# Edge pass 3 of a two-layer graph network: its masked column sums move from TensorE to GpSimd

## What was changed

The mask `lead` is multiplied into both terms of the normalisation (scale and, through it, minus mean times scale), so that h is zero at edges that don't lead. The copy of the mask for TensorE (`lead_now`) is gone. The two products per step over the partitions (line 860) are replaced by one addition per step on GpSimd, in a new tile `acc` of 128 x 2 x 320, which is cleared ahead of e3's gathers. GpSimd adds step s - 8 behind the gathers of step s. Two products with ones, after the last step, sum `acc` over the partitions, and the statistics wait for those.

```diff
--- before.py
+++ after.py
@@ -266,7 +266,7 @@
         osb = sb("osb", [P, 2, 2, 2 * D])
         lead_f = sb("lead_f", [P, T])
         lead = sb("lead", [P, T])
-        lead_now = sb("lead_now", [P, 4, 2])
+        acc = sb("acc", [P, 2, 5 * C])
         g_sb = sb("g_sb", [P, 2, C + 1])
         z_sb = sb("z_sb", [P, 3, C])
         row_sb = sb("row_sb", [1, 5 * C])
@@ -356,10 +356,10 @@
         e2 = named("e2", "differences chain_m weighted up gram message")
         e2 |= after(e1, "own others eq sidx stats root norm relu turned ht merged add")
         e2_got, e2_out, tp_in = sems("e2_got", 4), sems("e2_out", 1), sems("tp_in", 2)
-        e3 = named("e3", "chain_p chain_l lead lead_now m_turned mt a_done a b b_turned bt o_done o summed")
+        e3 = named("e3", "chain_p chain_l lead acc m_turned mt a_done a b b_turned bt o_done o summed")
         e3 |= after(e2, "stats root norm relu turned ht")
         e3_got, eo_out, ex_out, msg_got = sems("e3_got", 4), sems("eo_out", 2), sems("ex_out", 4), sems("msg_got", 4)
-        fs = named("fs", "chain grams grams_end products z sums var root weights")
+        fs = named("fs", "chain grams grams_end whole products z sums var root weights")
         p2 = named("p2", "biased chain_a chain_b stats root norm relu turned ht y out")
         y_in, y_out = reused(x_in, G, XS), sems("y_out", 2)
         f = named("f", "chain rows")
@@ -524,10 +524,17 @@
             def e3_step(s):
                 if s.live():
                     gather(e3_got, s, 1, x1_tab, e3_free)
+                if s.live(8):
+                    done(pool, e3["o"], s, 8)
+                    done(pool, e3["summed"], s, 9)
+                    last = g.tensor_tensor(acc[:], acc[:], osb[:, s.slot(8, 2), :, 0:5 * C], ALU.add)
+                    last.then_inc(e3["summed"].sem, 1)
 
             pool.wait_ge(e3["relu"].sem, e3["relu"].base)
             all_landed(pool, e2_got, S, dmas=2)
-            run_written_out(S, 0, e3_step)
+            g.memset(acc[:], 0.0).then_inc(e3["acc"].sem, 1)
+            pool.wait_ge(e3["acc"].sem, 1)
+            run_written_out(S, 8, e3_step)
 
 
             def p2_step(s):
@@ -853,14 +860,6 @@
                     done(pe, e3["relu"], s, 2)
                     done(pe, e3["ht"], s, 3)
                     turn(h2[:, s.slot(2, 2), :, 1:ROW], bank[0], e3["turned"])
-                if s.live(6):
-                    done(pe, e3["o"], s, 6)
-                    done(pe, e3["lead_now"], s, 6)
-                    for i in range(2):
-                        last = mm(bank[7][0:1, 0:5 * C], lead_now[:, s.slot(6, 4), i:i + 1],
-                                  osb[:, s.slot(6, 2), i, 0:5 * C],
-                                  start=(s.k == 6 and i == 0), stop=(s.k == S + 5 and i == 1))
-                    last.then_inc(e3["summed"].sem, 1)
                 if s.live(4):
                     done(pe, e3["b"], s, 4)
                     done(pe, e3["bt"], s, 5)
@@ -885,11 +884,15 @@
                             last = mm(y, ht[:, s.slot(4, 4), at], sc_w[:, k, :], start=False, stop=True)
                     last.then_inc(e3["o_done"].sem, 1)
 
-            run(pe, S, 6, e3_step)
+            run(pe, S, 4, e3_step)
 
 
             mm(bank[4][:, 0:2 * P], zeros[:, 0:P], zeros[:, 0:2 * P], start=False, stop=True
                ).then_inc(fs["grams_end"].sem, 1)
+            pe.wait_ge(e3["summed"].sem, S)
+            for i in range(2):
+                last = mm(bank[7][0:1, 0:5 * C], ones[:, 0:1], acc[:, i, :], start=(i == 0), stop=(i == 1))
+            last.then_inc(fs["whole"].sem, 1)
             pe.wait_ge(fs["grams"].sem, 1)
             for i in range(2):
                 mm(bank[i][0:C, 0:C], g_sb[:, i, 1 - i:1 - i + C], sc_twice[:, i, :], start=True,
@@ -1270,7 +1273,7 @@
 
             def one_over(sm, a, n, s, d):
 
-                one = Chain(dve, sm["chain_b"], 1, s.at(d))
+                one = Chain(dve, sm["chain_b"], 2 if sm is e3 else 1, s.at(d))
                 done(dve, sm["root1" if sm is p1 else "root"], s, d)
                 one.mark(v.reciprocal(rs[:, 0, a, 0, 0:n], sd[:, 0, a, 0:n]))
                 return one
@@ -1512,10 +1515,10 @@
                 if s.live():
                     sums = edge_moments(e3, e3_got, s, 2)
                 if s.live(1):
+                    r = rs[:, 0, s.slot(1, 2), 0, 0:2]
+                    norm.wait()
+                    norm.mark(v.tensor_tensor(r, r, pair(lead, s, 1), ALU.mult))
                     minus_mean(e3, norm, s.slot(1, 2), 2)
-                if s.live(3):
-                    done(dve, e3["summed"], s, 7)
-                    v.tensor_copy(lead_now[:, s.slot(3, 4), :], pair(lead, s, 3)).then_inc(e3["lead_now"].sem, 1)
                 if s.live():
                     mean_variance(e3, sums, "stats", 0, s.slot(0, 2), 2)
                 if s.live(3):
@@ -1554,7 +1557,7 @@
             def statistics():
                 one = Chain(dve, fs["chain"])
                 dve.wait_ge(fs["grams_end"].sem, 1)
-                dve.wait_ge(e3["summed"].sem, S)
+                dve.wait_ge(fs["whole"].sem, 1)
                 v.tensor_copy(g_sb[:, 0, :], gram0[:, 0:C + 1])
                 v.tensor_copy(row_sb[:], bank[7][0:1, 0:5 * C])
                 v.tensor_copy(g_sb[:, 1, 0:C], gram1[:, 0:C]).then_inc(fs["grams"].sem, 1)
```

## What the kernel has to compute

```python
eps = 1e-5
h = relu(layernorm(x)); x = x + L0(src, dst, h)       # normalised sum over edges, x is 50000 x 256
h = relu(layernorm(x)); x = x + L1(h, ...)            # 12500 edges: src gathers, dst receives
# inside L1, with C = 64 and h0 | h1 the scalar and vector parts of h:
msg0 = segment_sum(m0e, rcv, n);  msg1 = segment_sum(m1e, rcv, n)
A0 = msg0 @ W_lin0;  A1 = einsum('ncx,cd->ndx', msg1, W_lin1)
vv = sum(A1 * A1, -1)
B0 = Wc0[:,0]*A0 + Wc0[:,1]*A0*A0 + Wc0[:,2]*vv + Wc0[:,3]*A0**3 + Wc0[:,4]*A0*vv
B1 = (Wc1[:,0] + Wc1[:,1]*A0 + Wc1[:,2]*A0*A0 + Wc1[:,3]*vv)[..., None] * A1
o0 = B0 @ WB0 + h0 @ Wsc0
o1 = einsum('ncx,cd->ndx', B1, WB1) + einsum('ncx,cd->ndx', h1, Wsc1)
mu = mean(o0, 0);  var = mean((o0 - mu)**2, 0)        # over all 50000 nodes
nrm1 = mean(sum(o1 * o1, -1) / 3, 0)
n0 = (o0 - mu) * rsqrt(var + eps) * gamma0 + beta0
n1 = o1 * (rsqrt(nrm1 + eps) * gamma1)
```

## Where the time went without the edit

| what | before |
|---|---|
| median of 3 runs, us | 2295.44 (2293.29 to 2296.96) |
| profiled execution, its own time, us | 2294.78 |
| its span, us | 2292.7 |
| busy share of the span PE / DVE / ACT / POOL | 81% / 80% / 68% / 52% |
| the same from 1600 to 1700 us, inside e3 (busy us of 100) | 100.00 / 92.97 / 86.69 / 36.05 |
| TensorE's granted clock from 1600 to 1700 us | 1.00 |
| line 860, the weighted sums, first to last start, us | 1504.6 to 1757.2 |

### Profiler output for the unedited kernel

One profiled execution on the slowest core, in us unless ns is written; L12 is line 12 of the kernel. 1 busy time (PEld: TensorE's weight loads), 2 busy tenths in 40 slices (PEclk: granted clock), 3 DMA queues, 4 the chain that ended last, 5 costly groups with the idle time before them and its releaser, 6 DMA issues.

```text
span 2292.7 us, 52946 instructions
## 1 busy us (share of the span) xinstructions
PE 1853.5 (81%) x13930; PEld 1462.5 (64%) x13930; DVE 1823.1 (80%) x8033; ACT 1553.5 (68%) x3485; POOL 1182.3 (52%) x1159
## 2 busy tenths in 40 slices
PE   6979999999999987888577877499998888888200
PEld 4657777777777765666366666387786777777200
DVE  5789999999999855554388888499997999989664
ACT  3768888888888744444376666388886888888200
POOL 2126765555555467777667777533330112111476
PEclk9989999999999999999799899799999999999655
DMA  4674444444444344444356666556664777777785
GB/s 163 238 201 169 155 166 163 151 165 157 158 166 160 130 70 80 80 80 80 64 106 120 120 117 121 109 183 198 192 193 137 277 279 278 277 278 279 246 269 180
DMA packets 195484, 387.11 MB, mean 169 GB/s; under 512 B 50096, under 2 KB 88781, under 8 KB 195366
## 3 DMA queue, kind: packets, MB, share of 16 engines
q1 hardware_dynamic: 122678, 310.43, 39.1%
q0 software_dynamic: 59584, 74.91, 17.5%
q10 hardware_dynamic: 13104, 0.61, 0.7%
HBM read 194.86 MB, written 193.49 MB: 169 GB/s over the span
## 4 chain that ended last, share of the span: by engine, by line
PE 40%; DVE 17%; issue 16%; POOL 13%; DMA 6%; ACT 6%; SPq 1%; DVEq 1%; ACTq 0%; POOLq 0%
PE bank L755 11%; POOL big L483 5%; PE bank L915 4%; PE bank L729 4%; POOL x_tab L494 4%; DVE st L1258 4%; PE bank L775 3%; PE bank L718 3%; DMA big<-x_tab,idx 3%; PE bank L860 2%; POOL msg_tab L494 2%; PE bank L884 2%; ACT hb L1006 2%; DVE x1b L1336 2%; PE bank L873 2%
## 5 line engine op out<-in xcount | busy, mean ns | idle before, releaser
L1258 DVE BATCH_NORM_STATS2 st<-big 128x6 f32<-128x256 f32 x686 | 246.9, 414 | 210.0 <-DMA big<-in_x_dram,idx 126.0
L755 PE MATMUL bank<-w_sb,ht 128*128 128x256 f32 x1568 | 391.7, 393 | 0.0
L755 PEld LDWEIGHTS bank<-w_sb,ht 128*128 128x128 f32 x1568 | 282.7, 190 | 75.0 <-issue 44.6
L483 POOL DMA_INDIRECT big<-x_tab,idx x196 | 194.0, 990 | 182.7 <-ACT h L1006 125.7
L729 PE MATMUL bank<-ident,hb 128*128 128x128 f32 x1568 | 211.3, 278 | 52.2 <-ACT hb L1006 27.9
L960 ACT ACTIVATE sd<-mv,eps_col 128x4 f32<-128x4 f32 (+1 forms) x441 | 128.7, 292 | 181.8 <-DVE mv L1267 178.4
L538 POOL TENSOR_TENSOR big<-big,bias 128x256 f32<-128x256 f32 x98 | 71.6, 731 | 343.0 <-ACT hb L1006 296.7
L462 POOL DMA_INDIRECT node_edge<-node_tab,idx x196 | 188.2, 960 | 88.7 <-issue 52.3
L729 PEld LDWEIGHTS bank<-ident,hb 128*128 128x128 f32 x1568 | 175.5, 142 | 86.6 <-ACT hb L1006 39.9
L915 PE MATMUL bank<-fin_w,ht 128*128 128x128 f32 x1568 | 210.1, 288 | 24.7 <-ACT ht L1142 24.7
L972 ACT ACTIVATE h2b<-x1b,rs 128x256 f32<-128x256 f32 x392 | 214.6, 598 | 12.5 <-DVE rs L1321 1.6
(11 more groups left out here) (242 smaller groups left out, 4702.6 us busy)
## 6 DMA issues: line engine op xcount, KB each, us to landing
big<-in_x_dram SPq DMA_DIRECT2D x97, 512.0 KB, 3.8
x_tab<-x1b SPq DMA_DIRECT2D x97, 512.0 KB, 2.9
big<-x_tab SPq DMA_DIRECT2D x97, 512.0 KB, 3.8
out_dram<-x1b SPq DMA_DIRECT2D x97, 512.0 KB, 2.9
msg_tab<-zeros SPq DMA_DIRECT2D x50, 256.0 KB, 2.2
tpw_tab<-tpb SPq DMA_DIRECT2D x49, 256.0 KB, 2.0
tpb<-tpw_tab SPq DMA_DIRECT2D x49, 256.0 KB, 2.7
big<-msg_tab SPq DMA_DIRECT2D x49, 256.0 KB, 3.0
```

Source lines behind the costliest of these rows:

```text
L483: pool.indirect_dma_start(xg[:, s.slot(0, 4), i, :], None, table, rows_of(idx3[:, which, t:t + 1])).then_inc(got_sems[s.slot(0, 4)].sem, 16)
L755: last = mm(y, ht[:, q, (2 * j + k) * P:(2 * j + k + 1) * P], w_sb[:, k, :], start=False, stop=(j == 1 and k == 1))
L1258: last = v.bn_stats(st[:, k, j, :], row)
```

## Timing with the edit

Change in run time: +2.6%.

| what | before | after |
|---|---|---|
| median, us | 2292.7 (2289.99 to 2296.96, 8 runs) | 2352.2 (2348.44 to 2359.75, 8 runs) |
| ratio to before, 95% interval | | 1.0261 (1.0247 to 1.0275) |
| span of the profiled execution, us | 2292.7 | 2346.7 |
| 1600 to 1700 us, busy PE / DVE / ACT / POOL, us | 100.00 / 92.97 / 86.69 / 36.05 | 73.79 / 96.62 / 73.45 / 58.72 |

The change made the kernel about 60 us slower (2352.2 - 2292.7), and 54.0 us of it shows in the two spans. All of that lies in e3 and its end: the copy into `slot_sum`, the point of the statistics at which the sums have arrived, started at 1763.01 us before and at 1817.06 us after, 54.05 us later.

A forecast was written before the change was run, and what follows sets the result against it. TensorE bounds the third edge pass, with VectorE close behind and setting the step after the change. Terms 9 + 2 - 3 - 1.5 = 6.5 us off make 2289 us; predicted 2288.5 us, range 2279 to 2298 us.

The forecast's parts named there:

- TensorE's products: Third edge pass without line 860's products, 1.17 us a step: VectorE sets about 5.2 us, 9 us off over 44 steps.
- a forecast of 2 us: In the last steps, where VectorE has no gathers to look at, perhaps 2 us more go with the products.
- The interference of GpSimd with VectorE: Third edge pass: GpSimd's addition slows VectorE by 4% over 1.8 us of each step, giving back 3 us in all.
- the strongest way to a slower kernel: GpSimd's larger addition slows VectorE by 0.4 us a step instead of 0.07, ending at about 2301 us.
- The mask's product: In VectorE's normalisation: replaces a copy of the same size, plus an estimated 0.1 us wait for its result.
- The small terms: Addition 1.8 us, fitting the step; clearing ahead of the gathers about 1 us; last addition and closing products perhaps 0.5 us.

The follow-up runs named there:

- e3: Not a follow-up run: the kernel's third edge pass, where the change acts; its 48 steps took 254.8 us before and 308.2 us after.

## Review

### Why the prediction was wrong

**What happened.** GpSimd's new addition reads two operands from SBUF for 1.55 us in each of the 49 steps of the third edge pass. VectorE's polynomial and normalisation consist mostly of instructions with two SBUF inputs, and every addition but one, which met VectorE idle, held one of them until about its own end: typically a product over 128 x 2 elements, which took 1.47 us instead of 0.14 us. VectorE had become the engine that sets the step, so the hold went into the time nearly in full. From the polynomial's first result to its last, 48 steps later, it took 308.2 us instead of 254.8 us: 6.42 us a step on average instead of 5.31 us. With GpSimd clearing the same tile instead of adding to it, this stretch took 247.4 us, 1.27 us less per step, and the kernel 2283.16 us against 2352.2 us.

**TensorE's products were worth little by themselves: right, with a gain somewhat over-sized.** The prediction had TensorE at the limit with 1.17 us of products per step to lose, and VectorE close behind with about 5.2 us. With the clearing in place of the addition, the step was 5.16 us on average, TensorE was busy 81.52 us of 100 and VectorE 95.66 us. The 48 steps took 7.3 us less than before, against a forecast of 9 us over some 44 of them, and from the polynomial's last result to the last copy of o it was 4.3 us instead of 5.9 us, against a forecast of 2 us. The kernel as a whole was 8.9 us faster than before (2292.03 to 2283.16 us). Part of the closeness is luck: the forecast took the step as 5.30 us and VectorE's idle time as 0.18 us from one step, while VectorE idled 7.03 us of the 100 us from 1600 to 1700 us, about 0.38 us a step, and 4.34 us of 100 with the clearing, so more than half of the idle time stayed.

**The interference of GpSimd with VectorE: the step that failed.** The prediction took it as 4% over the length of the addition, 0.07 us per step and 3 us in all, from a VectorE addition that took 0.58 instead of 0.56 us beside a GpSimd addition in node pass 2. Measured were 1.27 us per step, 60.8 us over 48 steps. The mistake was in the row that was chosen: that VectorE addition is `x1b<-bank,big`, one input from PSUM and one from SBUF, and it could go on (98 of them beside GpSimd took 0.56 to 0.60 us, 98 alone 0.56 to 0.58 us). The instructions of the edge pass are of the form `rs<-rs,lead`, `vv<-x1b`, `tmp_a<-poly_vv,vv`, all inputs from SBUF. The trace of the kernel before has one instruction of that kind beside a GpSimd addition, at the start of node pass 2, and it shows the hold: it took 0.36 us, where the same line otherwise takes 0.155 us there, and it ended 0.02 us behind the addition.

```profile
1772.84 0.73 POOL L538 TENSOR_TENSOR big<-big,bias 128x256 f32<-128x256 f32 x1 [3.47 <-ACT hb L1006]
```
```profile
1773.23 0.36 DVE L1281 SCALAR_TENSOR_TENSOR rs<-mv,rs 128x4 f32<-128x4 f32 x1
```

The risk was named, as the strongest way to a slower kernel, but priced at 0.4 us a step, less than a third of what came. Its sum was also a little low: 0.33 us more over 44 steps is 14.5 us, which makes some 2303 us and not 2301 us.

**That it is the reading of two SBUF inputs, against GpSimd's reading of SBUF, rests on these rows.** In the kernel after, instructions of VectorE that read one tensor ran through the addition at their usual length, a reciprocal of 0.18 us and statistics over 256 elements per partition of 0.41 us, while the two-input instruction behind each was held and took 1.19 us and 1.12 us. With a clearing of 0.65 us, which writes and doesn't read, two-input instructions ran beside it unheld, at 0.26 and 0.42 us; with an addition of half the size, 0.88 us, the product over 2 elements took 0.80 us. A gather of 1.50 us on GpSimd held none either, so the length of its instruction isn't the reason. With the mask's product taken out, the next two-input instruction was held in its place for the same 1.47 us, and the kernel still took 2331.53 us. The Trainium skill states this in "SBUF — State Buffer", section "Who interferes with whom": a VectorE instruction with two SBUF inputs contends with a GpSimd instruction that reads SBUF, not with one that only writes it, and the loser is blocked, not slowed. This case's traces agree: 1.47 us for the whole addition, 0.80 us for half of it, no hold for the clearing. No run here has a GpSimd arithmetic instruction with a single large SBUF input, so how many inputs GpSimd must read is not shown.

**The mask's product: mis-sized beside the addition.** It was taken as the old copy's equal plus 0.1 us for a wait. Taken out beside the addition, it gave back 0.33 us a step, its own 0.14 us included: 15.6 of the 53.5 us by which the 48 steps had grown. It is no second cause of its own. With the product kept and the addition replaced by the clearing, the steps were shorter than before, and with the sums left on TensorE the mask's product cost nothing that could be measured: ratio to before 1.0002 (0.9992 to 1.0011).

**The small terms.** GpSimd's addition was forecast at 1.8 us and took 1.55 us. Two gathers and the addition fit in a step, as forecast. Whether the clearing ahead of the pass, forecast at 1 us, delayed it can't be told: it took 1.22 us, but the polynomial's first result came at 1495.1 us before, at 1494.9 us after and at 1490.5 us in the run with the clearings, which has the same one ahead of the pass. The end of the pass cost 2.5 us and not 0.5 us: from ScalarE's last copy of o to the copy of the sums it was 9.69 us instead of 7.22 us. Of that, 1.05 us came as the last addition held VectorE once more in front of its copies, with the closing products of 2.29 us ending just ahead of these. The other 1.42 us came in products that both kernels have, which ran at a granted clock of 0.50 instead of 1.00, a term that the sum didn't have.

### What to carry to other kernels

Work that moves to an idle GpSimd isn't free for VectorE: list where each operand lies, and count every VectorE instruction with two SBUF inputs as stopped while a GpSimd addition that reads SBUF runs. When VectorE sets the pace, the price is most of the length of the GpSimd instruction (here 1.27 of 1.55 us a step), however small the VectorE instruction that it meets. A row that is to show how two engines get along must have the same kinds of operands as the new pair; one with a PSUM operand said nothing of this one. It pays to search the whole trace for such a row, as a single one can be enough: here it stood at 0.36 us against 0.155 us.

### What the runs showed of the hardware

- The addition of 128 x 640 float32 elements on GpSimd took 1.55 us, that of 128 x 320 0.87 us (medians of 49); the clearing of 128 x 640 took 0.65 us in the steps and 1.22 us once ahead of the pass.
- The start times in the trace don't always tell which instruction ran first. One VectorE addition is recorded from 1642.62 us, 0.6 us ahead of GpSimd's at 1643.22 us, with a usual length of 0.29 us, and still took 2.30 us, to 0.16 us behind the end of GpSimd's. Two of line 1530 and one of line 1520 in the first steps are of the same kind. Why is open; no run was made for it.

```profile
1642.62 2.30 DVE L1550 TENSOR_TENSOR bsb<-tmp_a,tmp_b 128x128 f32<-128x128 f32 x1
1643.22 1.54 POOL L530 TENSOR_TENSOR acc<-acc,osb 128x640 f32<-128x640 f32 x1
```

- GpSimd's first gather of a step took 1.50 to 1.52 us in the kernel after and 0.96 us with the addition halved, and 1.31 us with the mask's product taken out, while the second took 0.95 us in all three. The gathers were not on the chain of waits in the part shown, and the cause was not tested.
- With TensorE no longer busy without a gap (73.79 us of 100), its granted clock in e3 was 0.91 after (1600 to 1700 us) and 1.00 before. At the end of the pass, TensorE was busy 0.39 us of the two from 1808 to 1810 us, and from 1810 to 1817 us the granted clock was 0.50, its lower level (1.2 GHz); the closing products took 0.737 us a record. With the clearing in place of the addition they took 0.432 us at a clock of 1.00 (1743 to 1745 us), and the clock in e3 was 1.00.
